# Loading x by tiles of 128 channels with one DMA a tile, storing by rows of pixels, and a new order of stages

**Profiler page.** One profiled execution on the slowest core, in us unless ns is written; L12 is line 12 of the kernel. 1 busy time (PEld: TensorE's weight loads), 2 busy tenths in 40 slices (PEclk: granted clock), 3 DMA queues, 4 the chain that ended last, 5 costly groups with the idle time before them and its releaser, 6 DMA issues.

```text
span 119.7 us, 2023 instructions
## 1 busy us (share of the span) xinstructions
PE 103.7 (87%) x648; PEld 87.0 (73%) x648; DVE 93.2 (78%) x178; ACT 65.5 (55%) x110; POOL 61.2 (51%) x50
## 2 busy tenths in 40 slices
PE   5922997899999999999899999998999999999300
PEld 2402886679978978977599797896899989899200
DVE  1028399999998998998999889879891969699940
ACT  0000534364785684867779788798797382912000
POOL 8970089991196097079029999908879000000000
PEclk9998599999999999999999999999999999999955
DMA  1899999852340187160000000000000024553574
GB/s 53 249 286 299 272 262 244 217 151 51 72 120 0 27 193 244 46 165 5 0 0 0 3 0 0 5 0 0 0 8 0 0 68 128 139 147 94 155 194 138
DMA packets 12989, 12.08 MB, mean 101 GB/s; under 512 B 1713, under 2 KB 11185, under 8 KB 12978
## 3 DMA queue, kind: packets, MB, share of 16 engines
q1 hardware_dynamic: 9858, 9.66, 31.2%
q10 hardware_dynamic: 3120, 2.29, 6.8%
HBM read 5.46 MB, written 3.15 MB: 72 GB/s over the span
## 4 chain that ended last, share of the span: by engine, by line
PE 54%; DVE 8%; issue 7%; POOL 5%; ACT 3%; DVEq 0%; POOLq 0%; ACTq 0%
PE ps L299 17%; PE ps L318 15%; PE ps L394 7%; POOL xm L691 5%; PE ps L349 5%; PE ps L381 4%; PE ps L293 3%; PE ps L289 3%; DVE xs L642 2%; DVE xs L643 1%; DVE od L637 1%; ACT zl L477 1%; PE ps L384 1%; DVE xm L597 1%; ACT zs L480 1%
## 5 line engine op out<-in xcount | busy, mean ns | idle before, releaser
L299 PE MATMUL ps<-xm,wt 97*97 97x272 f32 x128 | 30.6, 394 | 0.4 <-DVE y L612 0.3
L691 POOL TENSOR_TENSOR xm<-y,xm 96x544 f32<-96x544 f32 x16 | 21.0, 1345 | 19.0 <-DVE y L570 13.8
L299 PEld LDWEIGHTS ps<-xm,wt 97*97 97x97 f32 x128 | 20.5, 164 | 8.3 <-issue 0.8
L699 POOL TENSOR_TENSOR xm<-y,xm 96x544 f32<-96x544 f32 x16 | 21.0, 1351 | 4.3 <-DVE y L612 4.3
L293 PE MATMUL ps<-k_fwdo,yo 128*128 128x256 f32 x48 | 13.3, 425 | 5.4 <-DMA k_fwdo<-c_fwdo 4.4
L293 PEld LDWEIGHTS ps<-k_fwdo,yo 128*128 128x128 f32 x48 | 9.8, 208 | 8.3 <-DMA k_fwdo<-c_fwdo 5.3
L423 ACT ACTIVATE xp<-ps 128x512 f32<-128x512 f32 (+1 forms) x12 | 7.5, 624 | 10.7 <-PE ps L293 7.7
L557 DVE SCALAR_TENSOR_TENSOR o2l<-ps,o2h 97x544 fp32r<-97x544 f32 x16 | 11.6, 723 | 2.1 <-ACT o2h L452 1.9
L443 ACT ACTIVATE up<-ps,k_lam 96x544 f32<-96x544 f32 x16 | 11.1, 712 | 3.0 <-PE ps L318 1.4
L612 DVE SCALAR_TENSOR_TENSOR y<-ps,up 96x544 f32<-96x544 f32 x16 | 11.4, 720 | 1.6 <-ACT up L462 0.9
L433 ACT ACTIVATE oh<-ps 97x544 fp32r<-97x544 f32 x16 | 10.0, 622 | 4.2 <-PE ps L299 4.2
(11 more groups left out here) (53 smaller groups left out, 191.9 us busy)
## 6 DMA issues: line engine op xcount, KB each, us to landing
out<-xs SPq DMA_DIRECT2D x30, 96.0 KB, 2.2
xm<-xp SPq DMA_DIRECT2D x12, 204.0 KB, 3.8
xs<-x ACTq DMA_DIRECT2D x16, 96.0 KB, 5.4
xs<-x SPq DMA_DIRECT2D x16, 96.0 KB, 5.5
wt<-w_slots SPq DMA_DIRECT2D x4, 145.5 KB, 7.2
xm<-xp SPq DMA_DIRECT2D x4, 136.0 KB, 3.0
k_fwdo<-c_fwdo ACTq DMA_DIRECT2D x1, 512.0 KB, 7.7
k_invo<-c_invo SPq DMA_DIRECT2D x1, 512.0 KB, 4.6
```

What stands on the lines that cost most here:

```text
L299: last = nc.tensor.matmul(o[0:m, k, 0:HALF], lhsT, rhs[:, k * HALF:(k + 1) * HALF], start=True, stop=True)
L691: nc.gpsimd.tensor_tensor(xx, y0[s][:], xx, ALU.add).then_inc(x1_p, 1)
L699: nc.gpsimd.tensor_tensor(zz, y1[s][:], zz, ALU.add).then_inc(z_p, 1)
```

**Timings so far.**

- median of the runs: 121.94 us
- the profiled execution: 121.49 us
- its span, first to last instruction: 119.7 us
- what lies around the span: 1.79 us
- busy: TensorE, VectorE, ScalarE, GpSimd: 103.7, 93.2, 65.5, 61.2 us
- moved by DMA: 12.08 MB

**Task.**

```python
xf = jnp.fft.rfft2(x, axes=(1, 2), norm='ortho')           # (4, 32, 17, 192)
o1r = relu(einsum(xr, w1[0]) - einsum(xi, w1[1]) + b1[0])  # per block: 24 x 24
o1i = relu(einsum(xi, w1[0]) + einsum(xr, w1[1]) + b1[1])
o2r = softshrink(einsum(o1r, w2[0]) - einsum(o1i, w2[1]) + b2[0], 0.01)
o2i = softshrink(einsum(o1i, w2[0]) + einsum(o1r, w2[1]) + b2[1], 0.01)
out = jnp.fft.irfft2(o2r + 1j * o2i, s=(32, 32), axes=(1, 2), norm='ortho') + x
```

**Change tried.** The host lays x out as six tiles in the order of the partitions, and the output by batch and partition. One DMA brings a tile (512 KB, 4 KB a partition in one piece), or half a tile for tiles 0 and 1 (2 KB a partition in one piece). DFT8 t waits for its own tile alone. Tile 0 and tile 1 come half on each queue, tile 2 on ScalarE's, tiles 3 and 4 on SyncE's in LOAD 3, and tile 5 on SyncE's at the head of LOAD 4, which moves ahead of FWD 4. The output is written into two buffers that lie over the loaded tiles 0 to 2 (`ob`), so that batch b waits until batch b - 2 has been stored; a store carries two writes of VectorE (384 KB), the last batch's second half goes in two of 192 KB, the last of them on ScalarE's queue. WARM goes from 4 to 3. In the list, MLP2B 0 goes ahead of MLP1B 3; the places of some DFT8 entries change too, but only against entries of other engines.

```diff
-ORDER = [("LOAD", 2), ("DFT8", 0), ("LOAD", 3), ("FWD", 0), ("DFT8", 1), ("DFT8", 2), ("DFT8", 3), ("FWD", 1),
+ORDER = [("LOAD", 2), ("DFT8", 0), ("DFT8", 1), ("LOAD", 3), ("FWD", 0), ("FWD", 1), ("DFT8", 2), ("DFT8", 3),
...
-WARM = 4
+WARM = 3
...
-        xs = sb("xs", [P, HI, WI, B * C])
+        x_all = sb("x_all", [P, F_TILES * HI * WI * P])
+        n = HI * WI * P
+        xs = [x_all[:, n * t:n * (t + 1)].rearrange("p (i j c) -> p i j c", i=HI, j=WI) for t in range(F_TILES)]
+        n = HI * WI * C
+        ob = [x_all[:, n * i:n * (i + 1)].rearrange("p (i j c) -> p i j c", i=HI, j=WI) for i in range(2)]
...
-            def load_x(b):
-                for i in range(HI):
-                    for j in range(WI):
-                        sp.dma_start(xs[:, i, j, b * C:(b + 1) * C], x_v[b, i, :, j]).then_inc(in_x[b], 16)
+            def load_x(t):
+                sp.dma_start(xs[t], x[t]).then_inc(in_x[t], 32)
...
             def store(b):
                 for i in range(HI):
-                    for j in range(WI):
-                        if b < B - 1 or i == 0 or j % 2 == 0:
-                            if j % 2 == 0:
-                                sp.wait_ge(out_ready, 2 * HI * b + 2 * i + j // 2 + 1)
-                            sp.dma_start(out_v[b, i, :, j], xs[:, i, j, b * C:(b + 1) * C]).then_inc(stored, 16)
+                    if b < B - 1 or i == 0:
+                        sp.wait_ge(out_ready, 2 * HI * b + 2 * i + 2)
+                        sp.dma_start(out[b, :, i], ob[b % 2][:, i]).then_inc(stored[b], 16)
+                    else:
+                        sp.wait_ge(out_ready, 2 * HI * b + 2 * i + 1)
+                        sp.dma_start(out[b, :, i, 0:2], ob[b % 2][:, i, 0:2]).then_inc(stored[b], 16)
...
-            for b in range(2):
-                for j in range(WI):
-                    sp.dma_start(xs[:, 0, j, b * C:(b + 1) * C], x_v[b, 0, :, j]).then_inc(in_x[b], 16)
-                if b == 0:
-                    sp.dma_start(k_fwde[:], c_fwde.rearrange("n p f -> p n f")).then_inc(in_kf[0], 16)
+            sp.dma_start(xs[0][:, 0], x[0, :, 0]).then_inc(in_x[0], 16)
+            sp.dma_start(k_fwde[:], c_fwde.rearrange("n p f -> p n f")).then_inc(in_kf[0], 16)
+            sp.dma_start(xs[1][:, 0], x[1, :, 0]).then_inc(in_x[1], 16)
...
-                    elif b < B:
-                        load_x(b)
+                    elif b == 3:
+                        load_x(3)
+                        load_x(4)
                     else:
+                        load_x(5)
                         for k, c in ((k_id, c_id), (k_inve, c_inve), (k_invl, c_invl), (k_invo, c_invo)):
...
+                    act.wait_ge(out_ready, 2 * HI * B)
+                    act.dma_start(out[b, :, 1, 2:4], ob[b % 2][:, 1, 2:4]).then_inc(stored[b], 16)
+
+            act.dma_start(xs[0][:, 1], x[0, :, 1]).then_inc(in_x[0], 16)
+            act.dma_start(k_fwdo[:], c_fwdo.rearrange("n p f -> p n f")).then_inc(in_kf[1], 16)
+            act.dma_start(xs[1][:, 1], x[1, :, 1]).then_inc(in_x[1], 16)
+            act.dma_start(xs[2], x[2]).then_inc(in_x[2], 32)
...
-                for b in batches(t):
-                    dve.wait_ge(in_x[b], 16 * HI * WI)
+                dve.wait_ge(in_x[t], 32)
...
+                if b >= 2:
+                    dve.wait_ge(stored[b - 2], 32)
                 for i in range(HI):
-                    r = xs[:, i, :, b * C:(b + 1) * C]
+                    r = ob[b % 2][:, i]
```

More of the change, by code:

```diff
@@ L57 @@
 F_CLASSES = (((TWOS, QUAD), (0, TWOS)), ((0, QUAD), (QUAD, TWOS)))
-ORDER = [("LOAD", 2), ("DFT8", 0), ("LOAD", 3), ("FWD", 0), ("DFT8", 1), ("DFT8", 2), ("DFT8", 3), ("FWD", 1),
-         ("FWD", 2), ("MLP1A", 0), ("FWD", 3), ("DFT8", 4), ("MLP1B", 0), ("MLP1A", 1), ("FWD", 4), ("DFT8", 5),
-         ("MLP1B", 1), ("LOAD", 4), ("MLP1A", 2), ("FWD", 5), ("HERMITE", 0), ("HERMITE", 1), ("MLP1B", 2),
-         ("MLP2A", 0), ("HERMITE", 2), ("MLP1A", 3), ("MLP1B", 3), ("MLP2B", 0), ("MLP2A", 1), ("MLP2B", 1),
+ORDER = [("LOAD", 2), ("DFT8", 0), ("DFT8", 1), ("LOAD", 3), ("FWD", 0), ("FWD", 1), ("DFT8", 2), ("DFT8", 3),
+         ("FWD", 2), ("MLP1A", 0), ("DFT8", 4), ("FWD", 3), ("LOAD", 4), ("MLP1B", 0), ("MLP1A", 1), ("DFT8", 5),
+         ("FWD", 4), ("MLP1B", 1), ("MLP1A", 2), ("FWD", 5), ("HERMITE", 0), ("HERMITE", 1), ("MLP1B", 2),
+         ("MLP2A", 0), ("HERMITE", 2), ("MLP1A", 3), ("MLP2B", 0), ("MLP1B", 3), ("MLP2A", 1), ("MLP2B", 1),
          ("MLP2A", 2), ("TRANS", 0), ("HERMITE", 3), ("MLP2B", 2), ("MLP2A", 3), ("MLP2B", 3), ("TRANS", 1),
@@ L72 @@
 NX = 4
-WARM = 4
+WARM = 3
 F_TILES = B * C // P
 F_EVEN = 2 * EVEN
-def batches(t):
-    return range(t * P // C, ((t + 1) * P - 1) // C + 1)
 def pieces(t):
@@ L149, in afno2 @@
         in_sign = sem("in_sign")
-        in_x = [sem(f"in_x{b}") for b in range(B)]
+        in_x = [sem(f"in_x{t}") for t in range(F_TILES)]
         zero_done = sem("zero_done")
@@ L191, in afno2 @@
         out_ready = sem("out_ready")
-        stored = sem("stored")
+        stored = [sem(f"stored{b}") for b in range(B)]
         steps = [(st, b, i) for st, b in ORDER if st in STEPS for i in range(STEPS[st])]
@@ L266, in _ @@
                     store(b)
-            sp.wait_ge(stored, 16 * HI * WI * B)
+            for b in range(B):
+                sp.wait_ge(stored[b], 16 * (2 if b < B - 1 else 3))
         @block.tensor
@@ L495, in invo @@
                 if b == B - 1:
-                    for j in range(1, WI, 2):
-                        act.wait_ge(out_ready, 2 * HI * b + 2 + j // 2 + 1)
-                        act.dma_start(out_v[b, 1, :, j], xs[:, 1, j, b * C:(b + 1) * C]).then_inc(stored, 16)
-            for b in range(2):
-                for j in range(WI):
-                    act.dma_start(xs[:, 1, j, b * C:(b + 1) * C], x_v[b, 1, :, j]).then_inc(in_x[b], 16)
-                if b == 0:
-                    act.dma_start(k_fwdo[:], c_fwdo.rearrange("n p f -> p n f")).then_inc(in_kf[1], 16)
-            for i in range(HI):
-                for j in range(WI):
-                    act.dma_start(xs[:, i, j, 2 * C:3 * C], x_v[2, i, :, j]).then_inc(in_x[2], 16)
+                    act.wait_ge(out_ready, 2 * HI * B)
[4 more added lines that the diff above has]
+            act.dma_start(xs[2], x[2]).then_inc(in_x[2], 32)
             stages = {"FWD": fwd, "MLP1A": mlp1a, "MLP1B": mlp1b, "MLP2A": mlp2a, "MLP2B": mlp2b, "TRANS": trans,
@@ L801 @@
     args = [nc.dram_tensor(n, a.shape, f32, kind="ExternalInput").ap() for n, a in arrays.items()]
-    out = nc.dram_tensor("out", (B, H * W, C), f32, kind="ExternalOutput").ap()
+    out = nc.dram_tensor("out", (B, P, HI, WI, C), f32, kind="ExternalOutput").ap()
     afno2(nc, *args, out)
     r = run_bass_kernel_spmd(nc, [arrays], core_ids=[0])
-    return r.results[0]["out"].reshape(B, H, W, C)
+    y = r.results[0]["out"].reshape(B, HP, WP, HI, WI, C)
+    return y.transpose(0, 3, 1, 4, 2, 5).reshape(B, H, W, C)
```

10 lines of the change are left out of this document (6 added, 4 removed).

**Outcome.** The kernel now needs 4.9% less time.

The changed kernel takes 115.8 us (median of 11 runs, 114.62 to 116.19) against 121.94 us (10 runs, 120.27 to 123.22) of the kernel before, on the same chip: a ratio of 0.951 [0.945, 0.957], 6.1 us. The prediction was 117.9, so the direction and the two places of the gain are as forecast. The time is 2.1 us lower, though: it lies outside the forecast's own range of 116.9 to 119.0 and at the very edge of the wide one, 115.8 to 120.6. The profiled execution took 115.96 us with a span of 114.1; the span before was 119.7. The 5.6 us between the spans are what the terms have to add up to.

A forecast was written before the change was run, and what follows sets the result against it. Bounds: a start waiting for loads, a middle at TensorE's pace, an end of VectorE finishing and output leaving, held by SyncE's store issues. 2.6 (start) + 1.4 (end) = 4.0 us off 121.94 gives 117.9; range 116.9 to 119.0, wide 115.8 to 120.6.

The forecast's parts named there:

- The start by bytes: Start: fewer bytes ahead and longer pieces land tile 1 2.8 us earlier, at about 11.1; MLP1A 0 comes 2.6 us earlier.
- rival 2: Start: loads go at the tables' rate, MLP1A 0 at 18.9, gains 4.3 and 1.9 at the end, 115.7 us; chance 0.14.
- The instructions of issue cost nothing here: Start: fewer x load issues, 32 to 8, gain nothing because the queues are behind before and after.
- k_fwdo and the chain of 9.35 us: Start: `k_fwdo` lands at 9.1 after 7.7 us, taken as 9.3; MLP1A 0 follows tile 1's landing by 9.35 us.
- The copies: Start: tile 0's first copy into slots, which MLP1A 0 also needs, lands between 18.0 and 21.1.
- Rival 1: Start: copies into slots hold MLP1A 0 to 21.1 to 22.0, gain 1.2 to 2.1 there, 119.3 us; chance 0.22.
- The clock: Start: after a TensorE pause of 3.5 us the 2.4 GHz level may last; counted 0, worst case 0.9 us.
- rival 3: Start: clock falls to 1.2 GHz in the shorter pause, FWD 1 and 2 slip 0.9, 118.8 us; chance 0.08.
- The middle: MLP1A 0 to last matmul: keeps its 88.4 us if nobody else falls behind; counted 0.
- the cover of 0.8 us: Middle: tile 5, issued at 29.8, lands at 34.4, 0.8 us before VectorE takes it at 35.2.
- The end: After VectorE's last write: fewer stores with longer pieces end the kernel 1.4 us earlier, between bounds of 1.0 and 1.9.
- Rival 4: Start: tile 2 lands too late, at 20.1, MLP1A 0 at 25.9, 123.2 us; chance 0.10.

The follow-up runs named there:

- experiment 1: Kernel before with only the new output layout and stores, its loads, order and WARM old: 121.31 us, 0.988 of the kernel before.
- experiment 2: Changed kernel with the 32 old stores of 96 KB, its loads, list and warm-up kept: 116.77 us, 0.954 of the kernel before.
- Experiment 5: Changed kernel with every half tile in four DMAs cut by columns, pieces of 512 bytes: 118.87 us, 0.986 of the kernel before.
- experiment 6: Changed kernel with every half tile in four DMAs cut by partitions, 32 each, pieces of 2 KB: 119.65 us, 0.992 of the kernel before.
- experiment 4: Changed kernel with tile 5 loaded in LOAD 3, ahead of the first copies into slots: 114.97 us, 0.939 of the kernel before.
- Experiment 8: Changed kernel with both halves of tile 1 issued ahead of the forward tables k_fwde and k_fwdo: 117.06 us, 0.969 of the kernel before.
- experiment 7: Changed kernel with GpSimd's second half of the weights moved behind its MLP1B 0 and MLP1B 1: 115.91 us, 0.962 of the kernel before.
- experiment 9: Changed kernel with GpSimd's second half of the weights all behind its MLP1B 1 and tile 5 loaded in LOAD 3: 117.86 us, 0.958 of before.
- experiment 10: Changed kernel with GpSimd's second half of the weights all behind its MLP1B 1, tile 5 not moved: 118.16 us, 0.965 of before.
- number 12: Changed kernel run again without any edit, in another group: 115.11 us, 0.953 of the kernel before.

**Why the prediction was right, and which terms were off.**

**What bounds the kernel.** Right: the start is a wait for loads, the end a queue of issues, the middle TensorE's. Experiments 1 and 2 take the two gains apart, and 4.9 of the loads with 1.65 of the stores make up the result but for 0.9 us, about what the collision below costs.

**The start by bytes: the term that was mis-sized.** Predicted 2.6 us, measured 4.7 at MLP1A 0. Tile 1 came 4.9 us earlier (13.88 to 9.01), where the forecast took 2.8 and its own bounds were 1.9 and 3.9. The amount was right: 2.49 MB were to have moved when tile 1 lands, and 272 GB/s over 9.01 us are 2.45. The rate was wrong. The forecast took nearly all of it from the table of before (11.3 us for that amount) and counted the long pieces at 0.2 us of landing, where its own bound on that side was 1.3. In fact 318 to 373 GB/s moved while the rate of before was 202 to 301.

Two steps went into that. One is the row leaned on: rival 2 (tile 1 at 9.6, MLP1A 0 at 18.9, 115.7 us), which had 0.14, took the 254 GB/s at a share of 0.62 and came nearer. The other is "The instructions of issue cost nothing here", with "The DMA engines are full in that time". They were not full at first: the share was 0.70 from 2 to 4 us, when pieces of 96 KB were all that was issued, about one in 0.7 us on each queue, and the first table followed at 3.4; now the tables are issued at 1.2, the share is 0.95, and 0.70 MB have moved by 4.0 us instead of 0.40. That the issues held the first loads back fits this, but no run changes the issues alone. Experiment 5 says how much can be due to long pieces in few DMAs: with short ones, and the same order of tiles and tables, tile 1 lands at 9.92, 0.9 us later than in the changed kernel and still 4.0 earlier than before. Its mean rate until then is 226 GB/s, that of before until 13.88 is 230 (3.19 MB), so those 4.0 us go with the fewer bytes moved by then, 2.24 MB, against the 2.6 us that the forecast gave to bytes. How the rest divides between pieces, number of DMAs and partitions is open (experiments 5 and 6).

That rival 2 met the median of 115.8 almost exactly is in part luck: its gain of 6.2 us had 4.3 for the start, which was 4.7, 1.9 for the end, which was 1.7, and nothing lost in the middle, where 0.8 were.

**k_fwdo and the chain of 9.35 us.** `k_fwdo` landed after 6.1 us instead of the old 7.7, and FWD 0 started at 7.37 instead of 9.3. From tile 1 to MLP1A 0 it is 9.53 us instead of 9.35.

**The copies.** They were to land between 18.0 and 21.1 and did not hold MLP1A 0, whose only releaser was VectorE's chain. Rival 1 fell by experiment 4: half a megabyte more ahead of them changed nothing.

**The clock.** As counted, no cost: the granted clock is 1.00 throughout the start. But the pause was 1.02 us and not 3.5, since `k_fwdo` came at 7.37 instead of 9.3 and the zeros lasted until 6.35 instead of 5.8. So the step from a pause of 3.5 us to a clock that lasts was not put to the test in the changed kernel, nor was rival 3. Experiment 8 did it, with 3.22 us and a fall.

**The middle.** Predicted 0, measured 0.8 lost in the profiled execution, so that one of the prediction's own signs of being wrong, a longer middle, was met. MLP1A 0 to the end of the last matmul, at 107.72, is 89.2 us instead of 88.4. MLP1A 0 to FWD 3 alone is 4.30 us instead of 3.71, so 0.6 of the 0.8 stands there, in the wait for `ol`. Behind it is the collision: from tile 1 to that `ol` it was 13.0 us instead of the 11.8 of before. The step that failed is "it keeps its length if nobody else falls behind", which looked at DMA and PSUM only, not at GpSimd. In the changed kernel GpSimd had `k_sign` at 10.33 instead of 15.32, and both its casts with their differences, instead of one, ran beside the sums of tiles 1 to 3. That this costs the 0.6 us is shown by experiments 7, 9 and 10: with the second half of the work gone from there, FWD 3 waits for nothing and starts at 21.6 to 22.0.

That the earlier loads bring the collision about is not so: tile 1 came earlier by the same 5 us as `k_sign`, the kernel with the old loads and new stores has the collision, and the one with the new loads and old stores keeps the 88.4 us that were forecast. It is a matter of a few tenths of a microsecond between the two landings, which the prediction could not have known; but it had no rival in which such a collision costs anything. The trace of before already had the sign: in the sums of tile 2 the addition at 20.85 took 1.15 us beside GpSimd's difference at 20.73, where the same one of tile 3, with GpSimd scaling its last row, took 0.41.

The other parts of the middle: tile 5 was issued at 28.67 instead of the forecast's 29.8, and VectorE took it at 33.90 without a wait. Its landing was put at 4.6 us after the issue, which was too short: where VectorE waited (by 0.50 in number 12, 0.72 and 0.67 in experiments 7 and 10) it was 5.8 to 5.9, where it did not it was 5.3 or less. So the cover of 0.8 us held in this profile because one error made up for another, and it is thin; why the landing differs is not shown. The swap was worth 0 for the reason given, the PSUM pair that the same `ol` empties. WARM was worth 0.

**The end.** Predicted 1.4, measured 1.7, with the last store issued by 0.2 us of the last write. In the first microsecond after it 383 GB/s moved at a share of 0.99, so the 304 of the earlier trace rows was too low a rate for the new stores, and the miss is small since the landing of one store (2.4 us) makes up most of the 2.97. The Trainium skill (DMA: Bandwidth & Descriptors, Issuing engines are not separate DMA queues) calls the time to issue a DMA usually small relative to the DMA itself. Each issue here is, 0.6 us against a landing of 2.2 before, but a row of them is not: 25 without a break took 18.20 us in experiment 2, which, with the old stores, ends 1.6 to 1.7 us later behind the last write.

**The sum.** 4.7 less 0.8 is 3.9, and with 1.7 it is 5.6, the difference of the spans. Predicted were 2.6 + 0 + 1.4. The chances that the prediction adds up for faster make 0.79 and not 0.80.

**Rival 4,** tile 2 too late, did not happen: it was there before 12.81. It came near only with short pieces (14.45, 0.91 us of wait).

**What to carry to other kernels.**

When a layout makes the pieces of a DMA longer and their number smaller, size the gain by the rate of transfers in the same trace that are already like that, and look at the share of the DMA engines in the first microseconds: where it is well under 1, the issues may count too. Keep a tile in one DMA over all its partitions; cutting it by partitions brought MLP1A 0 back to 22.34 us, 3.8 of the 4.7 gained.

Look for which engine's work falls beside which. Here GpSimd's weight work can fall on VectorE's last sums, and takes 0.8 us where it does. Whether it does hangs on tenths of a microsecond, in the kernel before as in the changed one, so one profile of each does not tell what belongs to the change.

Before moving such work, price the place where it goes. In the profiles of numbers 9 and 10, waits of TensorE of 1.73 and 1.41 us cost 1.7 us more in clock.
